# A two-layer model kernel: the boundary between passes of the first layer is reordered

## The diff under test

- The keys are stored by head, each half (khi, klo) as soon as it is made, with one semaphore for each head; before, both were stored whole after the fourth head.
- x4 and dt are projected along with x0 to x3, ahead of the pass they belong to, and VectorE takes all six there.
- The step-width chain stands ahead of every convolution; ScalarE makes the first tap of each convolution (product and bias) after its exp and log, and waits there for the stores of a head whose space it writes.
- For the rotation of the keys ScalarE copies the two halves, swapped, out of PSUM, GpSimd multiplies them by the sine and VectorE subtracts; before, VectorE did all of it. The copy of xn1b to xn1T stands behind that on GpSimd.
- The key sums lie in the tile gg, no longer in raw and a tile of their own.

The diff, without declarations of semaphores and the last wait for the stores:

```diff
@@ -161,7 +161,7 @@
         wm = sw("wm", [P, 2, NH, P])
 
         xdt, sq = (raw[:, 2 * j:2 * j + 2, TAPS - 1:].rearrange("p v (h i) -> p v h i", h=NH) for j in range(2))
-        ksum = [raw[:, 4, TAPS - 1:], sw("ksum1", [P, BLK])[:]]
+        ksum = [gg[:].rearrange("p c d -> p (c d)")[:, j * BLK:(j + 1) * BLK] for j in range(2)]
         bd = sw("bd", [P, 2, NH, NS])
         cd = sw("cd", [NS, 2, NH, P])
         state = sw("state", [NS, 2, NH, HD])
@@ -177,6 +177,7 @@
         ot = lm[:].rearrange("p v h i -> p (v h i)").rearrange("p (c d) -> p c d", d=D)
         xn1b = wm[:].rearrange("p v h i -> p (v h i)").rearrange("p (k t) -> p k t", t=BLK)
         ku = sw("ku", [P, BLK])
+        kswap = [ku, sw("ku1", [P, BLK])]
         sdec = ku[0:NS, :].rearrange("p (h d) -> p h d", h=NH)
 
         stats = sw("stats", [P, NC, 6])
@@ -322,7 +326,7 @@
         dt_ready, seg_ready, skip_ready, w_ready = sem("dt_ready"), sem("seg_operand_ready"), sem("skip_ready"), sem("w_ready")
         cd_ready, yg_ready, sq_ready, state_ready = sem("cd_ready"), sem("yg_ready"), sem("sq_ready"), sem("state_ready")
         xn1_ready, x1_ready, xn1_kept = sem("xn1_ready"), sem("x1_ready"), sem("xn1_kept")
-        k_stored, v_stored, rows_stored, cleared = sem("keys_stored"), sem("values_stored"), sem("rows_stored"), sem("cleared")
+        v_stored, rows_stored, cleared = sem("values_stored"), sem("rows_stored"), sem("cleared")
         route_dve, route_exp, route_psum = sem("route_dve"), sem("route_exp_done"), sem("route_psum_ready")
         scattered = sem("rows_scattered")
         out_stored = sem("out_stored")
@@ -362,11 +366,10 @@
 
         def taken_early(it):
 
-            return [(it, f"xnT{k}", "act" if it else "dve") for k in range(KD)] + [(it, f"x{m}", "dve") for m in range(NH)]
+            return [(it, f"xnT{k}", "act" if it else "dve") for k in range(KD)] + [(it, f"x{m}", "dve") for m in range(NCV)] + [(it, "dt", "dve")]
 
         def block_jobs(it):
-            jobs = [(f"x{NH}", "dve"), ("dt", "dve")]
-            jobs += [(f"z{m}", "act") for m in range(NH)]
+            jobs = [(f"z{m}", "act") for m in range(NH)]
             for m in range(MH):
                 jobs += [(f"gate{m}", "act")] if m < MH - 1 else []
                 jobs += [(f"up{m}", "dve")]
@@ -557,10 +560,11 @@
                 sp.wait_ge(xn1_ready, (it + 1) * NC)
                 sp.sem_inc(sp_passed, 1)
                 sp.dma_start(scratch["xn1"][bass.ds(it * BLK, BLK), :].rearrange("(c p) d -> p c d", p=P), xn1[:]).then_inc(rows_stored, 16)
-                sp.wait_ge(k_ready, (it + 1) * KVH)
-                sp.sem_inc(sp_passed, 1)
-                for t, n in ((khi, "khi"), (klo, "klo")):
-                    sp.dma_start(scratch[n][:, :, bass.ds(it * BLK, BLK)].rearrange("h d t -> d h t"), t[:].bitcast(F32)).then_inc(k_stored, 16)
+                for h in range(KVH):
+                    for t, n, done in ((khi, "khi", k_hi), (klo, "klo", k_ready)):
+                        sp.wait_ge(done, it * KVH + h + 1)
+                        sp.sem_inc(sp_passed, 1)
+                        sp.dma_start(scratch[n][h, :, it * BLK:(it + 1) * BLK], t[:, h, :].bitcast(F32)).then_inc(k_stored[h], 16)
                 if following < NPASS:
                     load_rope(following)
                 emptied(sp, it, f"v{NC - 1}")
@@ -712,6 +717,22 @@
                             emptied(pe, it, f"xnT{k}")
                         last = nc.tensor.matmul(b[:, :], winh[:, k, cols], xnl[:, k, :], start=False, stop=(k == KD - 1))
                     last.then_inc(psum_ready, 1)
+                b = begin_at(it, f"x{NH}")
+                cols = slice(DIN + NH * P, DIN + (NH + 1) * P)
+                for k in range(KD):
+                    nc.tensor.matmul(b[:, :], winh[:, k, cols], xnh[:, k, :], start=(k == 0), stop=False)
+                    nc.tensor.matmul(b[:, :], winl[:, k, cols], xnh[:, k, :], start=False, stop=False)
+                    last = nc.tensor.matmul(b[:, :], winh[:, k, cols], xnl[:, k, :], start=False, stop=(k == KD - 1))
+                last.then_inc(psum_ready, 1)
+                b = begin_at(it, "dt")
+                for c in range(NC):
+                    for k in range(KD):
+                        tok, dts = slice(c * P, (c + 1) * P), slice(2 * DIN + 2 * NS, NIN)
+                        d = b[:, c * NH:(c + 1) * NH]
+                        nc.tensor.matmul(d, xnh[:, k, tok], winh[:, k, dts], start=(k == 0), stop=False)
+                        nc.tensor.matmul(d, xnh[:, k, tok], winl[:, k, dts], start=False, stop=False)
+                        last = nc.tensor.matmul(d, xnl[:, k, tok], winh[:, k, dts], start=False, stop=(k == KD - 1))
+                last.then_inc(psum_ready, 1)
 
             pe.wait_ge(first_loaded, 16 * NFIRST)
             turn_input(0)
@@ -740,16 +761,6 @@
                         last = nc.tensor.matmul(b[0:rows, :], w(k), rhs[:, k, :], start=(k == 0), stop=(k == KD - 1))
                     end(last)
 
-                project_input(f"x{NH}", winh, winl, slice(DIN + NH * P, DIN + (NH + 1) * P), P)
-                b = begin("dt")
-                for c in range(NC):
-                    for k in range(KD):
-                        tok, dts = slice(c * P, (c + 1) * P), slice(2 * DIN + 2 * NS, NIN)
-                        d = b[:, c * NH:(c + 1) * NH]
-                        nc.tensor.matmul(d, xnh[:, k, tok], winh[:, k, dts], start=(k == 0), stop=False)
-                        nc.tensor.matmul(d, xnh[:, k, tok], winl[:, k, dts], start=False, stop=False)
-                        last = nc.tensor.matmul(d, xnl[:, k, tok], winh[:, k, dts], start=False, stop=(k == KD - 1))
-                end(last)
                 for m in range(NH):
                     project_input(f"z{m}", winh, winl, slice(m * P, (m + 1) * P), P)
 
@@ -1157,8 +1168,13 @@
                 act.wait_ge(sp_ready, it * 2 + 2)
                 nc.scalar.activation(spv[:, 2, :], spv[:, 2, :], ACT.Ln).then_inc(sp_act, 1)
 
+                for m in range(NCV):
+                    emptied(act, it, f"x{m}")
+                    if it and m < KVH:
+                        act.wait_ge(k_stored[m], 32 * it)
+                    nc.scalar.activation(acc[:, m, :], raw[:, m, TAPS - 1:], ACT.Identity, scale=convw[:, m, TAPS - 1:TAPS], bias=convb[:, m:m + 1]).then_inc(conv_begun, 1)
+
                 if it:
-                    act.wait_ge(k_stored, 32 * it)
                     act.wait_ge(v_stored, 32 * it)
                 for m in range(NH):
                     take(f"z{m}", zs[:, m, :], ACT.Sigmoid)
@@ -1213,9 +1229,25 @@
                 nc.scalar.activation(rstd[:], mv[:, :, 1], ACT.Sqrt).then_inc(sqrt_ready, 1)
                 for k in range(KD):
                     take(f"xn1T{k}", xn1b[:, k, :], ACT.Copy)
-                for h in range(KVH):
+                def swap_key(h):
+
+                    filled(act, it, f"k{h}")
+                    if h >= 2:
+                        act.wait_ge(k_summed, it * KVH + h - 1)
+                    b, H2 = bank(it, f"k{h}"), HD // 2
+                    nc.scalar.activation(kswap[h % 2][0:H2, :], b[H2:, :], ACT.Copy).then_inc(k_swapped, 1)
+                    nc.scalar.activation(kswap[h % 2][H2:, :], b[0:H2, :], ACT.Copy).then_inc(k_swapped, 1)
+
+                def key_hi(h):
+
                     act.wait_ge(k_summed, it * KVH + h + 1)
                     nc.scalar.activation(khi[:, h, :], ksum[h % 2], ACT.Copy).then_inc(k_hi, 1)
+
+                for h in range(KVH):
+                    swap_key(h)
+                    if h:
+                        key_hi(h - 1)
+                key_hi(KVH - 1)
                 for c in range(NC):
                     filled(act, it, f"v{c}")
                     nc.scalar.activation(vhi[:, c, :], bank(it, f"v{c}"), ACT.Copy).then_inc(vhi_ready, 1)
@@ -1414,6 +1446,10 @@
                     for k in range(KD):
                         emptied(pool, it + 1, f"xnT{k}")
                         nc.gpsimd.tensor_tensor(xnl[:, k, :], xf[:, k, :], xnh[:, k, :].bitcast(F32), ALU.subtract).then_inc(next_rest, 1)
+                pool.wait_ge(rope_loaded, (it + 1) * 32)
+                for h in range(KVH):
+                    pool.wait_ge(k_swapped, (it * KVH + h + 1) * 2)
+                    nc.gpsimd.tensor_tensor(kswap[h % 2][:], kswap[h % 2][:], sin[:], ALU.mult).then_inc(k_turned, 1)
                 emptied(pool, it, f"xn1T{KD - 1}")
                 nc.gpsimd.tensor_copy(xn1T[:, :, bass.ds(it * BLK, BLK)], xn1b)
                 if it == NPASS - 1:
@@ -1569,29 +1605,26 @@
                 def convolve(m):
 
                     emptied(dve, it, f"x{m}")
-                    link(V.tensor_scalar(acc[:, m, :], raw[:, m, TAPS - 1:], convw[:, m, TAPS - 1:TAPS], convb[:, m:m + 1], ALU.mult, ALU.add))
+                    dve.wait_ge(conv_begun, it * NCV + m + 1)
                     for k in range(TAPS - 2, -1, -1):
-                        linked()
```

(43 more changed lines are left out.)

## The computation

```python
xn = _layernorm(x)
zxbcdt = einsum('bld,ed->ble', xn, in_proj_w)      # z: 4x128, x: 4x128, B and C: 2x64, dt: 4
xBC = silu(causal_depthwise_conv(xBC, conv_w, conv_b))   # 4 taps over time
dt = softplus(dt + dt_bias)                        # the step width
y = _ssd(x, dt, A, B, C, D_skip)                   # the scan
y = y * sigmoid(z)                                 # then a norm by head and the output projection
g = silu(down(silu(gate(xn)) * up(xn)))            # 704 hidden, weights dequantised
x = x + s * g
xn1 = _layernorm(x)
k = rope(xn1 @ Wk); v = xn1 @ Wv                   # rope: (x1*cos - x2*sin, x1*sin + x2*cos)
router_logits = xn1 @ gate_weight.T
```

## Baseline

| what | value |
|---|---|
| median of 3 runs | 2115.05 us (2112.51 to 2116.24) |
| profiled execution: its time / its span | 2118.87 us / 2117.1 us |
| TensorE (PE) busy | 1916.8 us, 91% of the span |
| VectorE (DVE) busy | 1411.2 us, 67% |
| ScalarE (ACT) busy | 994.1 us, 47% |
| GpSimd (POOL) busy | 728.3 us, 34% |

### Its profile

The page is one execution under the profiler, slowest core; times in us unless marked ns, Lnnn a source line. Parts: engine busy times, 40 slices in busy tenths (PEclk is TensorE's granted clock), DMA queues, the critical chain, the costliest instruction groups (busy, mean ns, idle before and its releaser), DMA issues. The chain is left out here.

```text
span 2117.1 us, 35079 instructions
## 1 busy us (share of the span) xinstructions
PE 1916.8 (91%) x12480; PEld 1686.1 (80%) x12480; DVE 1411.2 (67%) x3529; ACT 994.1 (47%) x2030; POOL 728.3 (34%) x705
## 2 busy tenths in 40 slices
PE   6989999951689999999999999999999999998898
PEld 4757776730579988998898899889888988997887
DVE  6676767667676656766675666667666756766676
ACT  3333333330245555555565555455555555555344
POOL 1312221201733333335324333342443233336764
PEclk9999999985799999999999999999999999999999
DMA  7430303023532221142112113411121151111231
GB/s 279 175 130 1 130 1 120 1 100 104 174 103 72 61 84 50 52 114 88 48 57 60 58 43 93 114 53 55 41 77 43 55 152 54 43 54 34 58 114 46
DMA packets 125371, 168.87 MB, mean 80 GB/s; under 512 B 14465, under 2 KB 94097, under 8 KB 124689
## 3 DMA queue, kind: packets, MB, share of 16 engines
q1 hardware_dynamic: 111936, 132.92, 20.3%
q0 software_dynamic: 12448, 33.59, 4.7%
q10 hardware_dynamic: 816, 0.14, 0.1%
HBM read 101.58 MB, written 65.01 MB: 79 GB/s over the span
## 5 line engine op out<-in xcount | busy, mean ns | idle before, releaser
L1936 DVE TENSOR_TENSOR ptl<-score_banks,pth 128x512 fp32r<-128x512 f32 (+3 forms) x432 | 257.8, 622 | 233.5 <-ACT pth L1274 233.2
L1256 ACT ACTIVATE prob<-prob,negmax 128x128 f32<-128x128 f32 (+15 forms) x256 | 307.7, 1202 | 121.8 <-DVE prob L1889 121.0
L979 PE MATMUL bank<-pth,vh 128*128 128x256 f32 x1088 | 314.4, 289 | 25.0 <-DVE ptl L1936 24.7
L979 PE MATMUL bank<-pth,vl 128*128 128x256 f32 x1088 | 309.3, 284 | 0.0
L979 PE MATMUL bank<-ptl,vh 128*128 128x256 f32 x1088 | 309.0, 284 | 0.0
L926 PE MATMUL score_banks<-kh,qh 128*128 128x512 f32 (+3 forms) x640 | 271.2, 424 | 21.0 <-DVE prob L1889 13.6
L1274 ACT ACTIVATE pth<-score_banks 128x512 fp32r<-128x512 f32 (+3 forms) x432 | 221.1, 544 | 126.7 <-PE score_banks L965 122.9
L1889 DVE TENSOR_SCALAR_CACHE_REDUCE prob<-score_banks,negmax 128x512 f32<-128x512 f32 (+3 forms) x384 | 248.9, 648 | 45.3 <-PE score_banks L928 13.1
L1460 POOL DMA_DIRECT2D scratch_slot_y<-ym x128 | 71.0, 555 | 545.1 <-ACT ym L1310 534.8
L979 PEld LDWEIGHTS bank<-pth,vh 128*128 128x128 f32 x1088 | 206.5, 190 | 36.5 <-issue 26.8
L926 PE MATMUL score_banks<-kh,ql 128*128 128x512 f32 (+3 forms) x640 | 234.4, 366 | 0.0
(11 more groups left out here) (375 smaller groups left out, 4185.1 us busy)
## 6 DMA issues: line engine op xcount, KB each, us to landing
w1T<-in_L_ffn_gate_up_proj SPq DMA_DIRECT2D x128, 192.0 KB, 2.5
scratch_slot_x<-zero SPq DMA_DIRECT2D x64, 256.0 KB, 2.3
xr<-scratch_slot_x SPq DMA_DIRECT2D x128, 128.0 KB, 3.1
scratch_slot_y<-ym POOLq DMA_DIRECT2D x128, 128.0 KB, 2.9
w2T<-in_L_ffn_down_proj SPq DMA_DIRECT2D x128, 96.0 KB, 2.5
scratch_khi<-khi SPq DMA_DIRECT2D x4, 1024.0 KB, 4.4
scratch_klo<-klo SPq DMA_DIRECT2D x4, 1024.0 KB, 7.8
scratch_vhi<-vhi SPq DMA_DIRECT2D x4, 1024.0 KB, 8.4
```

The lines of the kernel that those rows point to most:

```text
L979: last = nc.tensor.matmul(ps[OB][:, 0:HPP * P], v[:, b, :], pt[:, b].rearrange("p i q -> p (i q)"), start=(b == 0 and x == 0), stop=(b == ...
L1256: nc.scalar.activation(row, row, ACT.Exp, bias=negmax[:, w % 2:w % 2 + 1], scale=-1.0, accum_out=rowsum[:, t % 4, i:i + 1]).then_inc(p_rea ...
L1936: V.tensor_tensor(ptl[:, at, i, :], turn_bank(w, g)[:, 0:n * P].rearrange("p (b q) -> p b q", q=P), pth[:, at, i, :].bitcast(F32), ALU.sub ...
```

## Measured

Change in run time: -1.1%.

The changed kernel took 2090.57 us (median of 4 runs, 2088.50 to 2093.54), the kernel before 2113.78 us (4 runs, 2111.69 to 2116.24): 0.9891 of its time, 95% interval 0.9873 to 0.9908, or 23.2 us less. Its profiled execution took 2089.68 us with a span of 2087.8 us. The profiled execution of the kernel before (2118.87 us) lies 5 us above that kernel's median, so the two traces differ by more (29.3 us in the spans) than the kernels do.

The account below looks back on a forecast made before the run. Up to the scan TensorE was taken as busiest, stopped by other engines at starts of passes 1 to 3. Three starts 24 to 30 us, pass 0 1 to 2, pass 3's end some 2, less a few: 28 less, 2087 us, range 2074 to 2102.

Parts of the forecast that it names:

- The stores would end earlier and free both VectorE and ScalarE: Starts of passes 1 to 3: key and value stores end earlier; VectorE's store wait was 16.6 us in three.
- the waits for z and hT together: TensorE at one pass start: 3 to 4.5 us gained from its waits for z and hT.
- Slow products behind the waits: TensorE at one pass start: 1 to 2 us gained on matmuls at the lower clock, an estimate.
- The first taps: Convolutions: VectorE loses the first tap of each, about 0.55 us.
- pass 0: First pass: 1 to 2 us gained from shorter convolutions.
- TensorE's 5.6 us for the hidden product hT: Starts of passes 1 to 3: TensorE stands still 5.6 us in two waits for hT.
- The rotation by three engines: Keys: VectorE loses two half multiplies of 0.69 us per key; price, ScalarE copies and GpSimd products on idle engines.
- The end of pass 3: Last pass, before the routing: some 2 us gained from shorter keys.
- 3.5 us from the move: Each pass start: x4 and step-width projections, 4.1 us on TensorE, move into its 3.26 us second-norm wait, gaining 3.5 us.
- 0.6 had been allowed: Second-norm wait: the moved projections overrun it by perhaps 0.6 us.
- 8 to 10 forecast: TensorE's sum at one pass start: the move, waits for z and hT, and slow matmuls, 8 to 10 us.

## Afterwards

### Why the prediction was right in its size and wrong in one of its two large terms

The forecast was 28 us less; 23.2 us were measured, on the forecast side and inside the range of 2074 to 2102 us. That the sum came near is in part luck: two of its terms were wrong in opposite directions.

**The main cause of the measured 23.2 us is that the stores of the keys start with the first head instead of after the fourth.** The kernel before with nothing but this took 2100.98 us against 2115.47 us, 14.5 us less; the changed kernel with nothing but the stores put back late took 2109.38 us, 18.8 us more than the changed kernel. The parts of the change do not add up: what each cost when undone sums to more than 23.2 us. The path is the store queue. One engine, SyncE, issues the values' stores behind the keys', ScalarE takes the gates z only when the values have landed (z3 lies over their space, and all four wait), and TensorE needs z's PSUM banks. Before, the values landed 34.2 us behind a pass's first key product (152.6 from 118.43), in the changed kernel 27.0 us (141.5 from 114.56); 3.2 us of this are the earlier issue of the last values' store, 4.0 us its shorter way to landing. With the key stores late, but z0 to z2 freed of the wait for the values, 9.5 us of the 18.8 came back. The Trainium skill, "DMA: Bandwidth & Descriptors", section "Queues, rings and completion order", says that each DMA engine takes the descriptors of a ring in their order. The trace of the kernel before agrees as far as its four stores go, which landed in the order of their issue (140.8, 146.4, 150.1 and 152.6 us). The last of them, 1 MB, took 11.4 us to land behind 2 MB of keys issued all together just ahead of the values, and 7.4 us in the changed kernel, where most of the keys had gone.

**What held, step by step.**

- The stores would end earlier and free both VectorE and ScalarE: right, and named. Its size came out low: the waits for z and hT together, whatever removed them, were put at 3 to 4.5 us for a boundary and the slow products behind them at 1 to 2 us, 4 to 6.5 us in all. Late stores alone cost 6.3 us a boundary, and the traces show 8.2 us gained net for each, with nothing from the move of the projections that the forecast counted beside it. A late landing delays ScalarE, VectorE (which waits for the values too, before hT) and TensorE's clock at once. With late stores the granted clock of the three boundary stretches was 0.89, 0.86 and 0.89, against 0.95, 0.89 and 0.96.
- Slow products behind the waits were put at 1 to 2 us a boundary, without a row for it. TensorE's busy time in the late-store run bears this out for that cause: 2.3 and 1.8 us at the first and third, 0.6 us at the second (41.67 against 41.03).
- The first taps were counted as 0.55 us each, mostly hidden. Putting them back on VectorE cost 8.2 us by the medians. In pass 0, where 1 to 2 us had been forecast for all that the change does, the traces show 2.9 us gained (43.2 to 40.3 us from TensorE's first product to the scan), and 43.6 us with the taps put back. The forecast also put TensorE's 5.6 us for the hidden product hT at the starts of passes 1 to 3; 3.5 us of it was in pass 0. There the stores alone left 3.18 us of it, the changed kernel 0.44 us, and the taps put back brought 2.45 us again.
- The rotation by three engines: feared as the price, it is a small gain. On VectorE alone it cost 3.8 us more. The forecast gave it two half multiplies less for VectorE, 1.4 us a key; the last two low halves of the keys then came 1.6 us later.
- The end of pass 3 was put at 2 us. From the first key product of the last pass to the routing's first product the traces show 52.16 us (444.98 to 497.14) and 50.96 us (416.78 to 467.74), 1.2 us, and at the first attention product 0.1 us of it is left.

**The step that failed.** "3.5 us from the move" at each of three starts, 10.5 us in all, from projecting x4 and the step width inside TensorE's 3.26 us wait for the second norm. With only that put back, the kernel took 2088.87 us, 1.7 us less than the changed one, which is within their spread: the move is not shown to bring anything. Three things were overlooked.

First, the wait was read at one boundary and counted at three. In the kernel before it was 3.26 us at the first, absent at the second and 2.96 us at the third; in the changed kernel with the projections put back it came at none. Two us of it are put down to a collision: the pair of VectorE products ahead of the norm took 2.76 us instead of 0.75 where it started 0.24 us behind a subtraction of GpSimd, and the norm followed 2 us later. All 14 such starts in 24 passes traced were slow, and none of the 10 where VectorE was first; that the two engines get in each other's way is read from this, no run moved GpSimd's subtraction. From the transposes of the next input to the first key product, the kernel before took 13.0, 9.4 and 12.0 us, the changed kernel 12.8 us each time, and the one with the projections put back 9.4 us each time. So the work of 4 us is about hidden where the wait exists, and lengthens this stretch by 3.4 us where it does not.

Second, with the projections put back TensorE's output projection in front of these transposes took 8.5 to 8.7 us in each of the three traced passes, where the changed kernel took 7.0. That leaves 1.8 to 2.2 us a pass, 5.7 us in three, by which the keys start later in the changed kernel (0.6 had been allowed). Why the output projection differs is open.

Third, at the start of a pass TensorE can be faster than z: at the second boundary the changed kernel ran into a 2.03 us wait for z, while the kernel with the projections put back had work there instead and took 41.80 us at each of its three boundaries without a stop. In the traces the boundaries gained 6.6 us by the move and the scan stretches lost 5.7 us.

**The sum in the traces.** Three boundaries gave 25.9 us (144.7 to 118.8), the scans of passes 0 to 2 took 1.5 us back, and pass 0 ahead of its scan gave 2.9 us; per boundary net 8.2 us, against 8 to 10 forecast (the terms as they stand add up to 7.5 to 10). This is more than the 23.2 us between the medians, because the profiled execution of the kernel before was 5 us slower than its median and that of the changed kernel 1 us faster; where in the execution these lie was not found.

### What to carry to other kernels

Where tiles share space in SBUF with data being stored, ask which store lands last and what stands ahead of it in the same queue; the first store's issue time moves all that follow, and here it was worth more than the engine work around it. When a profile shows one engine waiting for a store, look for a second one that waits for a later store at almost the same time: here removing VectorE's wait for the keys paid because ScalarE's for the values, 1 us behind, moved with it. And before filling an idle slot with work from elsewhere, look for the slot in every turn of the loop, ask what makes it, and whether the place the work is taken from is itself waiting.

### What the runs showed of the hardware

- Issuing a store can take longer while others are under way. In the late-store run one issue of a 256 KB store took 1.90 us (0.34 us for the first), and the values issued behind eight of them held z until 149.99. That the stores under way are the cause was not tested.
- VectorE and GpSimd can slow each other by which of them starts first: a pair of VectorE products of 128x256 took 2.76 us where it started 0.24 us behind a GpSimd subtraction of 128x512, and 0.75 us where it started 0.60 us ahead of it; GpSimd's pair of subtractions took 2.73 us in the first case and 3.23 us in the second.
- GpSimd's product of 128x512 is not a fixed cost. At the first boundary of the changed kernel it took 1.27 us for the first key and 1.54 to 1.68 us for the others, at the second 1.27 to 1.30 us for all four; that VectorE's work on SBUF tiles beside it is the reason was not tested.
- TensorE's granted clock falls without a long stop as well. At the second boundary of the changed kernel it was 0.50, the lower of its two levels (1.2 GHz), over the first 5.6 us, at the keys, behind a wait of 0.72 us, and 0.77 from 245 to 250 us, around the 2.03 us wait for z. It was 0.89 over the stretch, in which TensorE was busy for 41.03 of 43.10 us, and the stretch took 5 us more than its neighbours; in the kernel with x4 and dt in their own pass it was 0.96 there.
